# Wide attention, rearranged: high and low halves of a head stacked in 128 rows, two passes per score tile

## The chip, the cores and the metric

The kernel runs on one core of one Trainium2 chip. The metric is the device time of one execution in microseconds. Before the change three runs gave 1510.88, 1514.53 and 1517.61 us; the median is 1514.53 us.

## What is computed

A residual stream `x` of 8 sequences by 256 tokens by 128 features goes through four layers, each a gated attention over a context of the same size and a gated feed-forward part. The layers are of different kinds. The one that matters here is the attention of layer 1 ("wide attention"), with 16 heads of 64 features:

```python
q = layernorm(x) @ w_q                 # (8, 256, 128) @ (128, 1024)
k, v = split(context @ w_kv)           # each (8, 256, 1024), 16 heads of 64
s = (q_h @ k_h.T) * 64 ** -0.5         # 256 x 256 scores per head
x = x + tanh(g) * gate * (softmax(s) @ v_h, heads joined) @ w_out + b_out
```

Queries, keys and scores need more precision than one reduced-precision pass of TensorE gives, so each operand is split into a high part (rounded) and a low part (the rest), and a product is the sum of three: high x high, high x low, low x high.

## The kernel before

**Tiling.** `wide_attention` works through 64 pairs `m` (8 sequences b by 8 pairs p of heads); `n = 2m + s` counts heads. A pair's projection `project(m)` makes, in PSUM bank `QKB`, 128 rows of q (two heads of 64 rows) by 256 tokens in the left half and 128 rows of k in the right half: 6 matmuls of 256 columns, from the split weights and the split tokens (L2633 to L2635 are the three passes of `split_product`). `project_v` makes the values of a sequence in 4 pieces of 3 matmuls of 512 columns.

**Split.** ScalarE's `split(m)` rounds q into `qh` in two instructions of 64 rows, one for each head (L2743, which also multiplies by 0.125), and k into `kh` in one (L2744). VectorE's `split(m)` subtracts: two instructions of 64 rows give `ql` (L2851), one gives `kl` (L2853). `qh` and `ql` hold head s in its own 64 rows and zeros in the other 64 (cleared once, L2860 on VectorE and L2827 on GpSimd), so that a contraction over all 128 rows with the k of both heads gives one head's scores. All these tiles are double-buffered by pair.

**Scores.** `scores(n)` makes 256 x 256 scores of one head in one bank, as two tiles of 128 queries, with three passes each:

```python
pe.matmul(o, qh[:, m % 2, s, q], kh[:, m % 2, :], start=True, stop=False)
pe.matmul(o, qh[:, m % 2, s, q], kl[:, m % 2, :], start=False, stop=False)
i = pe.matmul(o, ql[:, m % 2, s, q], kh[:, m % 2, :], start=False, stop=True)
```

(L2666, L2667, L2668.) Before a pair's first scores TensorE waits for all three low parts of it.

**After the scores.** VectorE takes each row's maximum (L2881); ScalarE takes exponentials with row sums (L2792, two instructions a head); VectorE inverts the sums (L2858) and scales one half of the probabilities (L2888), GpSimd the other (L2836); TensorE turns them (L2677, 4 transposes a head), VectorE (even heads, L2894) or ScalarE (odd heads, L2787) copies them out of PSUM; TensorE multiplies by the values (L2690, 8 matmuls a pair); ScalarE copies the result (L2803). Once a sequence come the output projection (L2700, L2702), the residual, and the layer norm for the next sublayer.

**Order.** Each engine has its own list, written by hand. In iteration m TensorE issues `scores(2m)`, `project(m + 1)`, `turn(2m - 3)`, `pv(m - 3)`, `scores(2m + 1)`, `turn(2m - 2)`, and at some p one `project_v` for the next sequence or the output projection. `project(m + 1)` waits until `split(m)` has read `QKB`. ScalarE begins an iteration with `split(m + 1)`, VectorE has its own after the first maximum of the iteration. Ahead of the loop TensorE issues `project(0)`; the four value projections of the first sequence come after `scores(0)` and `project(1)`, through one bank `VB`, each waiting for ScalarE's copy of the one before (L2750). The weights are split in six pieces, two ahead of `split(0)` and four after it (L2765 on ScalarE, L2867 on VectorE).

**SyncE's queue.** It issues the context loads (`ct`), 17 loads of weights for the next sublayers, and nine transfers that clear `expert_rows`, a table in DRAM of a later sublayer, from a row of zeros (L2627). In the other two kinds of attention of this program SyncE also copies split parts from one SBUF tile to another (`L_q_stack<-L_parts`, L270 and L898: 64 rows read, 8 rows written, 64 KB each).

**The first feed-forward part** (`ffn`, before wide attention) has on SyncE only the loads for the next sublayers (L1590), issued from 192.6 to 197.3 us; the stage ends at about 376 us.

## Time and profile before

| | |
|---|---|
| runs | 1510.88, 1514.53, 1517.61 us |
| profiled execution | 1516.07 us |
| its span | 1514.3 us |
| mean granted TensorE clock | 0.908 of full speed |
| TensorE matmul busy | 1281.2 us (85%) |
| VectorE busy | 1013.5 us (67%) |
| ScalarE busy | 783.4 us (52%) |
| GpSimd busy | 584.9 us (39%) |
| DMA moved | 66.22 MB, 44 GB/s over the span |

The profiled execution is 1.5 us above the median of the runs, and 1.8 us of it lie outside the span. Busy time of matmuls overlaps (they are pipelined), so in the loop of wide attention the distance between two starts says more than a duration. Wide attention lies at about 376 to 741 us of the span. In the tables a line such as L2668 is a line of the kernel before, and PEld are the weight loads of TensorE.

### The profile page before, as it was taken

The numbers are of one execution on the slowest core, as the hardware profiler recorded it, in microseconds if no ns is written. First come the engines' busy times: TensorE is split into PE (matmuls) and PEld (weight loads), VectorE is DVE, ScalarE is ACT, GpSimd is POOL, SyncE is SP. The second block draws the span as 40 slices with busy tenths as digits, with TensorE's granted clock in tenths as the row PEclk, the third lists the DMA queues.
The fourth block names the chain that finished last, engine by engine and source line by source line (L and its number), as shares of the span: only waits on it lengthen the run. The fifth ranks groups of instructions, "written<-read, shape, count | busy, mean of one in ns | idle before, by whom it ended". The sixth has DMA issues, their size and how long they took to land. (4 is left out here: it accounts for less than half of the span.)

```text
span 1514.3 us, 29037 instructions
## 1 busy us (share of the span) xinstructions
PE 1281.2 (85%) x9236; PEld 1046.2 (69%) x9236; DVE 1013.5 (67%) x3176; ACT 783.4 (52%) x1905; POOL 584.9 (39%) x985
## 2 busy tenths in 40 slices
PE   3899878996699999999685888881966899789998
PEld 2777655896588888888584666651855778568886
DVE  5788544355587777778556777852335888487776
ACT  1456543200687777777430545550322556468886
POOL 6477710001254444444355001113325777712222
PEclk9999979898799999999895899975986999799999
DMA  3643020000900000000004652200216643044110
GB/s 72 108 70 57 10 70 1 1 2 9 256 23 5 2 5 5 1 2 2 1 1 57 96 98 42 42 9 23 48 41 102 110 82 40 2 58 84 49 50 14
DMA packets 68198, 66.22 MB, mean 44 GB/s; under 512 B 8769, under 2 KB 55874, under 8 KB 68050
## 3 DMA queue, kind: packets, MB, share of 16 engines
q1 hardware_dynamic: 66290, 60.76, 21.2%
q0 software_dynamic: 1760, 3.61, 1.2%
q8 instruction: 78, 1.28, 0.4%
q14 instruction: 70, 0.57, 0.2%
HBM read 31.36 MB, written 12.58 MB: 29 GB/s over the span
## 5 line engine op out<-in xcount | busy, mean ns | idle before, releaser
L2836 POOL TENSOR_SCALAR L_pn<-L_pn,L_rs 128x256 f32<-128x256 f32 x128 | 138.7, 1083 | 191.8 <-DVE L_rs L2858 189.1
L483 ACT ACTIVATE L_pt<-bank 128x384 f32<-128x384 f32 x256 | 122.3, 491 | 73.6 <-PE bank L353 72.0
L587 POOL TENSOR_SCALAR_AFFINE_SELECT L_pt<-L_pt 128x254 f32<-128x254 f32 x256 | 105.0, 410 | 78.5 <-ACT L_pt L483 77.0
L2792 ACT ACTIVATE L_pn<-bank,L_nm 128x256 f32<-128x256 f32 x256 | 119.3, 474 | 23.2 <-DVE L_nm L2881 23.2
L342 PE MATMUL bank<-L_k_stack,L_q_stack 128*128 128x192 f32 x512 | 123.6, 331 | 8.6 <-DVE L_mx L652 8.6
L2212 DVE TENSOR_TENSOR F_hl<-F_hs,F_hh 128x512 fp32r<-128x512 f32 x128 | 102.1, 824 | 36.0 <-ACT F_hh L2148 35.8
L593 POOL TENSOR_SCALAR_AFFINE_SELECT L_pt<-L_pt 128x254 f32<-128x254 f32 x256 | 104.9, 410 | 0.0
L353 PE MATMUL bank<-L_q_stack,L_k_stack 128*128 128x192 f32 x512 | 100.5, 282 | 4.7 <-DMA L_q_stack<-L_sh 4.5
L1257 DVE TENSOR_REDUCE L_mx<-bank 128x2 f32<-128x512 f32 x128 | 85.0, 679 | 28.9 <-PE bank L954 28.3
L342 PEld LDWEIGHTS bank<-L_k_stack,L_q_stack 128*128 128x128 f32 x512 | 91.7, 210 | 14.1 <-DVE L_mx L652 11.7
L2881 DVE TENSOR_REDUCE L_nm<-bank 128x2 f32<-128x512 f32 x128 | 87.5, 684 | 19.9 <-PE bank L2668 18.7
L656 DVE TENSOR_REDUCE L_mx<-bank 128x2 f32<-128x384 f32 x128 | 70.5, 551 | 38.1 <-PE bank L342 36.5
L1111 ACT ACTIVATE L_pt<-bank 128x512 f32<-128x512 f32 x128 | 74.6, 599 | 39.2 <-PE bank L964 37.8
L2186 POOL TENSOR_TENSOR F_sums<-F_sums 128x512 f32<-128x512 f32 x28 | 38.8, 1385 | 142.1 <-DVE F_sums L2226 142.1
L2666 PE MATMUL bank<-L_kh,L_qh 128*128 128x256 f32 x256 | 83.6, 326 | 6.3 <-DVE L_kl L2853 6.3
L1542 PEld LDWEIGHTS bank<-place_first,F_ht 128*128 128x128 f32 x768 | 87.9, 194 | 0.6
L1542 PE MATMUL bank<-place_first,F_ht 128*128 128x128 f32 x768 | 88.1, 277 | 0.0
L2145 ACT ACTIVATE F_hs<-bank 128x512 f32<-128x512 f32 x128 | 75.9, 593 | 23.1 <-PE bank L2086 22.0
L652 DVE CUSTOM_DVE_ANT_0 L_banded_scores<-bank,window_mask 128x192 bf16<-128x192 f32 x256 | 79.8, 348 | 9.6 <-PE bank L342 8.9
L954 PE MATMUL bank<-L_k_stack,L_q_stack 128*128 128x256 f32 x256 | 67.3, 353 | 22.2 <-DVE L_mx L1257 19.1
L2148 ACT CAST F_hh<-F_hs 128x512 fp32r<-128x512 f32 x128 | 79.5, 621 | 12.2 <-PE bank L2099 1.4
L353 PEld LDWEIGHTS bank<-L_q_stack,L_k_stack 128*128 128x128 f32 x512 | 78.3, 195 | 9.0 <-ACT L_pt L483 3.6
(463 smaller groups left out, 3695.2 us busy)
## 6 DMA issues: line engine op xcount, KB each, us to landing
L_q_stack<-L_parts SPq DMA_DIRECT2D x144, 64.0 KB
L_k_stack<-L_parts SPq DMA_DIRECT2D x144, 64.0 KB
expert_rows<-zrow SPq DMA_DIRECT2D x8, 1024.0 KB, 9.6
F_gb<-gate_rows SPq DMA_DIRECT2D x32, 256.0 KB, 3.9
L_ct<-in_ctxT SPq DMA_DIRECT2D x32, 128.0 KB, 4.9
place_middle<-in_F_W SPq DMA_DIRECT2D x16, 256.0 KB, 5.4
place_last<-in_F_W SPq DMA_DIRECT2D x16, 256.0 KB, 5.1
place_first<-in_F_W SPq DMA_DIRECT2D x9, 256.0 KB
```

The lines of the kernel that those rows point to most:

```text
L342: m = pe.matmul(NPS[n % 2][:, t * W:(t + 1) * W], QS[:, r, h, t * P:(t + 1) * P], KS[:, r, h, lo[t]:lo[t] + W], start=not masked, stop=Tru ...
L353: m = pe.matmul(TPS[n % 2][:, t * W:(t + 1) * W], KS[:, r, h, t * P:(t + 1) * P], QS[:, r, h, lo[t]:lo[t] + W], start=True, stop=True)
L483: act.activation(pt[:, n % PR, :, :], src, ACT.Exp, scale=scale).then_inc(p_ready, 1)
L587: g.affine_select(out=far, in_=far, compare_op=ALU.is_ge, fill=0.0, base=-1, pattern=[[WINDOW, TPB], [-1, P - 1]], channel_multiplier=1).t ...
L593: g.affine_select(out=near, in_=near, compare_op=ALU.is_ge, fill=0.0, base=WINDOW, pattern=[[-WINDOW, TPB], [1, P - 1]], channel_multiplie ...
L1257: v.tensor_reduce(mx[:, u % 2, h, :], NPS[n % 2][:, :].rearrange("p (t n) -> p t n", t=TPB), AX.X, ALU.max).then_inc(max_ready, 1)
L1542: m = pe.matmul(YB[n % 2][:, t * D:(t + 1) * D], ht[:, k % HR, f, t * P:(t + 1) * P], w["W2"][:, (x * FT + f) * D:(x * FT + f + 1) * D], s ...
L2212: v.tensor_tensor(hl[:, n % HRING, :], hs[:, f, :], hh[:, n % HRING, :].bitcast(F32), ALU.subtract).then_inc(hl_ready, 1)
L2666: pe.matmul(o, qh[:, m % 2, s, q], kh[:, m % 2, :], start=True, stop=False)
L2792: act.activation(pn[:, n % 4, t, :], NPS[n % 2][:, t * S:(t + 1) * S], ACT.Exp, bias=nm[:, n % 4, t:t + 1], accum_out=sm[:, n % 4, t:t + 1 ...
L2836: g.tensor_scalar(pn[:, n % 4, 0, :], pn[:, n % 4, 0, :], rs[:, n % 4, 0:1], None, ALU.mult).then_inc(norm0_ready, 1)
L2881: v.tensor_reduce(nm[:, n % 4, :], NPS[n % 2][:, :].rearrange("p (t n) -> p t n", t=TPB), AX.X, ALU.max, negate=True).then_inc(max_ready, 1)
```

## The change

Projections run three pairs ahead (`AHEAD, SLOTS = 3, 4`). ScalarE's split is one copy of 128 x 512 of `QKB` (now k left, q right) into rows 1 and 2 of a tile `parts`; VectorE's split is one subtraction into rows 0 and 3, so that `parts` holds k low, k high, q high, q low. The factor 0.125 moves into the split of `Wq`. SyncE then copies each head into a slot of `stack`: rows 0 to 63 get k low, k high, q high; rows 64 to 127 get k high and q low (their k low is zero, cleared once). A contraction over 128 rows of q (high over low) with k high (twice) is high x high + low x high; with k low over zero it is high x low. So a score tile takes two passes. Each pair needs four such transfers: two of 64 rows by 3 KB, two of 64 rows by 2 x 1 KB, 640 KB in all. The loads for later sublayers are issued two a pair from pair 2 on. The clearing of `expert_rows` moves to SyncE of the first `ffn`, behind its loads. Three projections and all four value projections of the first sequence now come before the first scores.

```diff
@@ -1588,6 +1588,10 @@
             def _(sp):
                 for s, dst, src in next_loads:
                     sp.dma_start(dst, src).then_inc(s, 16)
+                clear = c.zrow[:, 0:D].unsqueeze(1)
+                for start in range(0, NO_ROW + ZERO_ROWS, B * S):
+                    rows = c.rows[start:min(start + B * S, NO_ROW + ZERO_ROWS), :].rearrange("(p t) d -> p t d", p=P)
+                    sp.dma_start(rows, clear.broadcast_to([P, rows.shape[1], D])).then_inc(c.rows_cleared, 16)
 
             @block.scalar
             def _(act):
@@ -2587,14 +2591,16 @@
     ct_in = [ct0, ct1]
     wh_ready, wl_ready, th_ready, tl_ready = (sem(n) for n in ("weights_high", "weights_low", "tokens_high", "tokens_low"))
 
+    AHEAD, SLOTS = 3, 4
+    KL, KH, Q = range(3)
+    stacked = [sem(f"stacked{i}") for i in range(SLOTS)]
+    in_slot = lambda m: (stacked[m % SLOTS], 64 * (m // SLOTS + 1))
     CHUNKS = [("Wq", 0), ("Wk", 0), ("Wv", 0), ("Wv", 1), ("Wq", 1), ("Wk", 1)]
     with ExitStack() as own:
         sb = lambda n, s, d=F32: own.enter_context(nc.sbuf_tensor(pre + n, s, d))
         ct = sb("ct", [P, 2, S])
-        qh = sb("qh", [P, 2, 2, S], F32R)
-        ql = sb("ql", [P, 2, 2, S], F32R)
-        kh = sb("kh", [P, 2, S], F32R)
-        kl = sb("kl", [P, 2, S], F32R)
+        parts = sb("parts", [P, 2, 4, S], F32R)
+        stack = sb("stack", [P, SLOTS, 2, 3, S], F32R)
         split_w = {k: [sb(k + n, [P, H * W64], F32R) for n in ("h", "l")] for k in ("Wq", "Wk", "Wv")}
         tok = [sb("tokens_" + n, [P, 2, 2, S], F32R) for n in ("h", "l")]
         nm = sb("nm", [P, 4, TPB])
@@ -2614,17 +2620,27 @@
         with nc.Block() as block:
             @block.sync
             def _(sp):
-                for b in range(B):
-                    if b >= 2:
-                        sp.wait_ge(tl_ready, 2 * (b - 1))
+                def context(b):
+                    need(sp, tl_ready, 2 * (b - 1))
                     sp.dma_start(ct[:, b % 2, :], c.a["ctxT"][:, b * S:(b + 1) * S]).then_inc(ct_in[b % 2], 16)
-                    if b == 1:
-                        for s, dst, src in next_loads:
+
+                context(0)
+                context(1)
+                for m in range(M):
+                    sp.wait_ge(hi_ready, m + 1)
+                    sp.wait_ge(lo_ready, m + 1)
+                    need(sp, n_ready, 2 * (m - SLOTS + 1))
+                    for s in range(2):
+                        r = slice(W64 * s, W64 * (s + 1))
+                        sp.dma_start(stack[0:W64, m % SLOTS, s, :, :].bitcast(F32),
+                                     parts[r, m % 2, 0:3, :].bitcast(F32)).then_inc(in_slot(m)[0], 16)
+                        sp.dma_start(stack[W64:P, m % SLOTS, s, KH:Q + 1, :].bitcast(F32),
+                                     parts[r, m % 2, 1:4:2, :].bitcast(F32)).then_inc(in_slot(m)[0], 16)
+                    if m >= 2:
+                        for s, dst, src in next_loads[2 * (m - 2):2 * (m - 1)]:
                             sp.dma_start(dst, src).then_inc(s, 16)
-                        clear = c.zrow[:, 0:D].unsqueeze(1)
-                        for start in range(0, NO_ROW + ZERO_ROWS, B * S):
-                            rows = c.rows[start:min(start + B * S, NO_ROW + ZERO_ROWS), :].rearrange("(p t) d -> p t d", p=P)
-                            sp.dma_start(rows, clear.broadcast_to([P, rows.shape[1], D])).then_inc(c.rows_cleared, 16)
+                    if m % NP == NP - 1 and m // NP + 2 < B:
+                        context(m // NP + 2)
 
             @block.tensor
             def _(pe):
@@ -2642,11 +2658,11 @@
 
                 def project(m):
                     b, p = divmod(m, NP)
-                    need(pe, lo_ready, 3 * m)
+                    need(pe, lo_ready, m)
                     wait_split(b, 2 if p < NP // 2 and b == 0 else len(CHUNKS))
                     part = lambda k: [x[:, p * P:(p + 1) * P] for x in split_w[k]]
-                    split_product(QKB[:, 0:S], part("Wq"), [x[:, b % 2, 0, :] for x in tok])
-                    split_product(QKB[:, S:2 * S], part("Wk"), [x[:, b % 2, 1, :] for x in tok]).then_inc(qk_ready, 1)
+                    split_product(QKB[:, 0:S], part("Wk"), [x[:, b % 2, 1, :] for x in tok])
+                    split_product(QKB[:, S:2 * S], part("Wq"), [x[:, b % 2, 0, :] for x in tok]).then_inc(qk_ready, 1)
 
                 def project_v(b, i):
                     t, half = divmod(i, 2)
@@ -2658,14 +2674,16 @@
                 def scores(n):
                     m, s = divmod(n, 2)
                     if s == 0:
-                        pe.wait_ge(lo_ready, 3 * (m + 1))
+                        pe.wait_ge(*in_slot(m))
+                        if m == 0:
+                            pe.wait_ge(zeroed, 1)
                     need(pe, p_ready, 2 * (n - 1))
                     for t in range(TPB):
                         o = NPS[n % 2][:, t * S:(t + 1) * S]
                         q = slice(t * P, (t + 1) * P)
-                        pe.matmul(o, qh[:, m % 2, s, q], kh[:, m % 2, :], start=True, stop=False)
-                        pe.matmul(o, qh[:, m % 2, s, q], kl[:, m % 2, :], start=False, stop=False)
-                        i = pe.matmul(o, ql[:, m % 2, s, q], kh[:, m % 2, :], start=False, stop=True)
+                        both = stack[:, m % SLOTS, s, :, :]
+                        pe.matmul(o, both[:, Q, q], both[:, KH, :], start=True, stop=False)
+                        i = pe.matmul(o, both[:, Q, q], both[:, KL, :], start=False, stop=True)
                     i.then_inc(n_ready, 1)
 
                 def turn(n):
@@ -2711,17 +2729,19 @@
                 for s, all_loads in w["loaded"]:
                     pe.wait_ge(s, all_loads)
                 project(0)
+                project(1)
+                project_v(0, 0)
+                project(2)
+                for i in range(1, 4):
+                    project_v(0, i)
                 for m in range(M + 8):
                     b, p = divmod(m, NP)
                     for s in range(2):
                         n = 2 * m + s
                         if m < M:
                             scores(n)
-                        if s == 0 and m + 1 < M:
-                            project(m + 1)
-                        if m == 0 and s == 0:
-                            for i in range(4):
-                                project_v(0, i)
+                        if s == 0 and m + AHEAD < M:
+                            project(m + AHEAD)
                         if 0 <= n - 3 < 2 * M:
                             turn(n - 3)
                         if s == 0 and 0 <= m - 3 < M:
@@ -2737,11 +2757,9 @@
             def _(act):
                 def split(m):
                     act.wait_ge(qk_ready, m + 1)
-                    need(act, n_ready, 2 * (m - 1))
-                    for s in range(2):
-                        r = slice(W64 * s, W64 * (s + 1))
-                        act.activation(qh[r, m % 2, s, :], QKB[r, 0:S], ACT.Copy, scale=SC).then_inc(hi_ready, 1)
-                    act.copy(kh[:, m % 2, :], QKB[:, S:2 * S]).then_inc(hi_ready, 1)
+                    if m >= 2:
+                        act.wait_ge(*in_slot(m - 2))
+                    act.copy(parts[:, m % 2, 1:3, :].rearrange("p a n -> p (a n)"), QKB[:, :]).then_inc(hi_ready, 1)
 
                 def copy_v(b, i):
                     t, half = divmod(i, 2)
@@ -2762,7 +2780,8 @@
                 def weight_high(n):
                     k, half = CHUNKS[n]
                     cols = slice(half * 512, (half + 1) * 512)
-                    act.copy(split_w[k][0][:, cols], w[k][:, cols]).then_inc(wh_ready, 1)
+                    act.activation(split_w[k][0][:, cols], w[k][:, cols], ACT.Copy,
+                                   scale=SC if k == "Wq" else 1.0).then_inc(wh_ready, 1)
 
                 weight_high(0)
                 weight_high(1)
@@ -2770,16 +2789,22 @@
                 act.activation(g2[:], w["gate"], ACT.Tanh).then_inc(gate_ready, 1)
                 act.wait_ge(gate_ready, 1)
                 act.activation(g2[:], g2[:], ACT.Copy, scale=gate).then_inc(gate_ready, 1)
-                act.wait_ge(zeroed, 2)
                 split(0)
-                for n in range(2, len(CHUNKS)):
-                    weight_high(n)
+                weight_high(2)
+                weight_high(3)
+                split(1)
+                copy_v(0, 0)
+                weight_high(4)
+                weight_high(5)
+                split(2)
+                for i in range(1, 4):
+                    copy_v(0, i)
                 for m in range(M + 8):
                     b, p = divmod(m, NP)
                     for s in range(2):
                         n = 2 * m + s
-                        if s == 0 and m + 1 < M:
-                            split(m + 1)
+                        if s == 0 and m + AHEAD < M:
+                            split(m + AHEAD)
                         if s == 1 and 0 <= n - 4 < 2 * M:
                             k = n - 4
                             act.wait_ge(tr_ready, k + 1)
@@ -2792,9 +2817,6 @@
                                 act.activation(pn[:, n % 4, t, :], NPS[n % 2][:, t * S:(t + 1) * S], ACT.Exp,
                                                bias=nm[:, n % 4, t:t + 1],
                                                accum_out=sm[:, n % 4, t:t + 1]).then_inc(p_ready, 1)
-                        if m == 0 and s == 0:
-                            for i in range(4):
-                                copy_v(0, i)
                         if s == 0 and 0 <= m - 3 < M:
                             k = m - 3
                             act.wait_ge(pv_ready, k + 1)
@@ -2824,7 +2846,6 @@
                     g.tensor_tensor(tok[1][:, b % 2, 1, :], ct[:, b % 2, :], tok[0][:, b % 2, 1, :].bitcast(F32),
                                     ALU.subtract).then_inc(tl_ready, 1)
 
-                g.memset(ql[:].bitcast(F32), 0.0).then_inc(zeroed, 1)
                 token_low(0)
                 for m in range(M + 8):
                     if m % NP == 2 and m // NP + 1 < B:
@@ -2845,34 +2866,37 @@
             @block.vector
             def _(v):
                 def split(m):
-                    v.wait_ge(hi_ready, 3 * (m + 1))
-                    for s in range(2):
-                        r = slice(W64 * s, W64 * (s + 1))
-                        v.scalar_tensor_tensor(ql[r, m % 2, s, :], QKB[r, 0:S], SC, qh[r, m % 2, s, :].bitcast(F32),
-                                               ALU.mult, ALU.subtract).then_inc(lo_ready, 1)
-                    v.tensor_tensor(kl[:, m % 2, :], QKB[:, S:2 * S], kh[:, m % 2, :].bitcast(F32),
-                                    ALU.subtract).then_inc(lo_ready, 1)
+                    v.wait_ge(hi_ready, m + 1)
+                    v.tensor_tensor(parts[:, m % 2, 0:4:3, :], QKB[:, :].rearrange("p (a n) -> p a n", a=2),
+                                    parts[:, m % 2, 1:3, :].bitcast(F32), ALU.subtract).then_inc(lo_ready, 1)
 
                 def recip(n):
                     v.wait_ge(p_ready, 2 * (n + 1))
                     v.reciprocal(rs[:, n % 4, :], sm[:, n % 4, :]).then_inc(rc_ready, 1)
 
-                v.memset(qh[:].bitcast(F32), 0.0).then_inc(zeroed, 1)
+                v.memset(stack[W64:P, :, :, KL, :].bitcast(F32), 0.0).then_inc(zeroed, 1)
                 for s, all_loads in w["loaded"]:
                     v.wait_ge(s, all_loads)
                 def weight_low(n):
                     k, half = CHUNKS[n]
                     cols = slice(half * 512, (half + 1) * 512)
                     v.wait_ge(wh_ready, n + 1)
-                    v.tensor_tensor(split_w[k][1][:, cols], w[k][:, cols], split_w[k][0][:, cols].bitcast(F32),
-                                    ALU.subtract).then_inc(wl_ready, 1)
+                    high = split_w[k][0][:, cols].bitcast(F32)
+                    if k == "Wq":
+                        v.scalar_tensor_tensor(split_w[k][1][:, cols], w[k][:, cols], SC, high, ALU.mult,
+                                               ALU.subtract).then_inc(wl_ready, 1)
+                    else:
+                        v.tensor_tensor(split_w[k][1][:, cols], w[k][:, cols], high, ALU.subtract).then_inc(wl_ready, 1)
 
                 weight_low(0)
                 weight_low(1)
-                v.wait_ge(zeroed, 2)
                 split(0)
-                for n in range(2, len(CHUNKS)):
-                    weight_low(n)
+                weight_low(2)
+                weight_low(3)
+                split(1)
+                weight_low(4)
+                weight_low(5)
+                split(2)
                 for m in range(M + 8):
                     for s in range(2):
                         n = 2 * m + s
@@ -2892,8 +2916,8 @@
                             v.wait_ge(tr_ready, k + 1)
                             need(v, pv_ready, k // 2 - 1)
                             v.tensor_copy(pt[:, k % 4].rearrange("p t n -> p (t n)"), TRS[k % 2][:, :]).then_inc(pt_even, 1)
-                        if s == 0 and m + 1 < M:
-                            split(m + 1)
+                        if s == 0 and m + AHEAD < M:
+                            split(m + AHEAD)
                     if m >= 12 and (m - 12) % NP == 0 and (m - 12) // NP < B:
                         k = (m - 12) // NP
                         v.wait_ge(po_ready, k + 1)
```

## Rows read from the trace of the kernel before

**Rows 1.** Windows of one sequence each; busy us (count) by engine, clock, DMA share, GB/s

```profile
474.00:516.00 42.00, 41.80 (x322) 34.92 (x322) 33.47 (x88) 32.96 (x112) 19.65 (x20) 1.00 0.02 5
```

**Rows 2.** Waits in the loop, 474 to 642 us: total us, times, longest

```profile
DVE L_ql L2851 <- ACT L_kh L2744: 6.1, 28, 0.5
PE bank L2666 <- DVE L_kl L2853: 0.8, 4, 0.2
```

**Rows 3.** Timeline of TensorE in the loop: start us, length us, operation

```profile
559.92 0.28 PE L2667 MATMUL bank<-L_kl,L_qh 128*128 128x256 f32 x1
560.03 0.28 PE L2668 MATMUL bank<-L_kh,L_ql 128*128 128x256 f32 x1
560.15 0.28 PE L2666 MATMUL bank<-L_kh,L_qh 128*128 128x256 f32 x1
...
560.63 0.28 PE L2634 MATMUL bank<-L_tokens_l,L_Wqh 128*128 128x256 f32 x1
560.75 0.28 PE L2635 MATMUL bank<-L_tokens_h,L_Wql 128*128 128x256 f32 x1
...
561.75 1.08 PE L2690 MATMUL bank<-L_pt,L_vv 128*64 128x256 f32 x8
562.77 0.39 PE L2666 MATMUL bank<-L_kh,L_qh 128*128 128x256 f32 x1
...
564.01 0.38 PE L2666 MATMUL bank<-L_kh,L_qh 128*128 128x256 f32 x1
...
568.34 0.38 PE L2666 MATMUL bank<-L_kh,L_qh 128*128 128x256 f32 x1
```

**Rows 4.** Groups of instructions, 474 to 642 us: the third pass of the scores

```profile
L2668 PE MATMUL bank<-L_kh,L_ql 128*128 128x256 f32 x128 | 36.0, 282 | 0.0
```

**Rows 5.** The same groups: what the split costs, and copies of 128 x 512

```profile
L2851 DVE SCALAR_TENSOR_TENSOR L_ql<-bank,L_qh 64x256 fp32r<-64x256 f32 x64 | 27.0, 422 | 7.1 <-ACT L_kh L2744 6.1
...
L2743 ACT ACTIVATE L_qh<-bank 64x256 fp32r<-64x256 f32 x64 | 24.2, 378 | 25.0 <-PE bank L2635 23.1
...
L2894 DVE COPY L_pt<-bank 128x512 f32<-128x512 f32 x32 | 21.9, 683 | 0.0
...
L2853 DVE TENSOR_TENSOR L_kl<-bank,L_kh 128x256 fp32r<-128x256 f32 x32 | 13.6, 424 | 1.0
...
L2744 ACT CAST L_kh<-bank 128x256 fp32r<-128x256 f32 x31 | 11.5, 372 | 0.8
...
L2750 ACT COPY L_vv<-bank 128x512 f32<-128x512 f32 x16 | 9.3, 583 | 0.0
```

**Rows 6.** Timeline of the start of wide attention, 380 to 400 us

```profile
387.94 0.63 PE L2633 MATMUL bank<-L_Wvh,L_tokens_h 128*128 128x512 f32 x1
...
389.38 1.28 ACT L2792 ACT_TABLE_LOAD   x1
...
392.22 0.80 PE L2633 MATMUL bank<-L_Wvh,L_tokens_h 128*128 128x512 f32 x1 [2.79 <-ACT L_vv L2750]
...
398.31 0.42 PE L2666 MATMUL bank<-L_kh,L_qh 128*128 128x256 f32 x1
...
399.59 0.41 PE L2666 MATMUL bank<-L_kh,L_qh 128*128 128x256 f32 x1
```

**Rows 7.** Windows: the clearing alone, stack transfers alone twice, weight loads

```profile
395.00:405.00 10.00, 8.06 (x39) 6.58 (x39) 4.21 (x12) 4.35 (x14) 2.17 (x2) 0.71 1.00 283
888.00:889.00 1.00, 1.00 (x18) 0.42 (x16) 0.76 (x2) 0.74 (x2) 0.00 (x0) 1.00 0.50 68
889.00:890.00 1.00, 1.00 (x11) 0.87 (x8) 0.33 (x1) 0.47 (x2) 0.00 (x0) 1.00 0.60 72
894.00:895.00 1.00, 1.00 (x18) 0.42 (x12) 0.99 (x3) 0.01 (x1) 0.00 (x0) 1.00 0.82 270
```

**Rows 8.** Timeline of SyncE's queue during the stack transfers

```profile
888.29 0.61 SPq L898 DMA_DIRECT2D L_q_stack<-L_parts  x1
888.94 0.61 SPq L898 DMA_DIRECT2D L_k_stack<-L_parts  x1
```


## The prediction

> **What bounds the kernel now.** The page puts TensorE at 85% over the whole span, an average over stages with different limits, so I read the windows of wide attention, one sequence (eight pairs) each [rows 1]. There matmuls are busy for 41.8 of 42.0 us at full clock, VectorE for 33.5, ScalarE for 33.0, GpSimd for under 20, and the DMA engines are all but idle (share 0.02). That is one of six such windows in a row that look alike. The busy time of matmuls overlaps, so it proves little by itself. The list of waits does more: over four sequences TensorE waits 0.8 us for VectorE's low part of k and for nothing else that counts [rows 2]. The timeline then shows the pace [rows 3]: score matmuls of 256 columns start 0.11 and 0.12 us apart, 0.23 us for two, though each is listed with 0.28 us. The group of the third pass holds 128 such matmuls in four sequences, four a pair, with no idle time ahead of them [rows 4]. A pair without values takes 568.34 - 564.01 = 4.33 us; the mean of all is 42 / 8 = 5.25 us, since four of eight pairs also project values and one the output. So TensorE's list is the bound, and each instruction taken out of it is worth its spacing, until something else comes up.
>
> **The passes.** Four matmuls a pair go, over 64 pairs 256. At 0.115 us each that is 29.4 us, all on the path: 0.46 us a pair. The first scores after other work start their second matmul later than 0.12 us; that stays. Projections, transposes and the value products keep their numbers and only change places, three pairs ahead instead of one: nothing.
>
> **The split.** ScalarE now spends 2 x 378 + 372 = 1128 ns a pair on it, VectorE 2 x 422 + 424 = 1268 ns [rows 5]. After, each has one instruction of 128 x 512 out of PSUM. The nearest rows are ScalarE's copy, 583 ns, and VectorE's, 683 ns [rows 5]; VectorE's new one also reads a second operand, as its 128 x 256 does at 424 ns. So ScalarE drops 0.54 us and VectorE 0.58 us a pair. Neither is on the path, so I count nothing. But they are the cover of the first term. A sequence would need 33.0 - 4.4 = 28.6 us of ScalarE and 33.5 - 4.7 = 28.8 us of VectorE, against 42.0 - 3.7 = 38.3 us of TensorE. The short pairs are tighter. TensorE's becomes 4.33 - 0.46 = 3.87 us; ScalarE and VectorE need 3.6 us each by the mean of a sequence, its norms and value copies included. I walked one through, from its first score matmul: scores to 0.57 us, projection to 1.3 and its last result at 1.5, ScalarE's split to 2.1, VectorE's to 2.9. TensorE wants that at the next projection, 3.87 + 0.57 = 4.4 us, so 1.5 us are left; the second head's scores, which start 1.24 us ahead of the next pair now [rows 3], do not need it. What is late next would be the exponentials, wanted two heads later. Before, the same subtraction gated the next scores themselves; now it gates only the next projection. Gain from the waits that go: 0.8 us in four sequences, nothing.
>
> **The transfers.** They are new here, and they are what can go wrong. A pair moves 640 KB (655,360 bytes) from SBUF to SBUF. TensorE's pace of 5.25 - 0.46 = 4.79 us a pair asks for 137 GB/s, the short pairs for 169. No row shows such a transfer. The nearest in kind are the stack copies of the other attention, one window of 1 us each [rows 7]: 68 GB/s at a DMA share of 0.50, 72 at 0.60, with a new one of 64 KB issued every 0.65 us [rows 8] (100 GB/s asked for). Taken as they are, a pair would need 9.4 us; scaled to a full share of 1.00 they are 128 GB/s on average, 5.1 us. The nearest in size are the weight loads, 128 rows wide: 270 GB/s, 2.4 us a pair. I take 3.3 us, nearer to the loads: the share stops near a half while the queue is behind, as if half the engines had nothing to do, and those copies write into 8 rows at a time where the new ones write into 64 rows, in pieces of 1 to 3 KB where those have 1 KB. Then all is hidden, as a projection has three pairs, over 12 us, until it is used. Ends for the range: 2.4 and 9.4 us.
>
> What speaks against the change is a rule of the Trainium skill, page "SBUF — State Buffer", section "Door 1: The DMA port swizzle": 64 partitions reach only half of the ports (196 GB/s measured, 218 at most), and two transfers to the two halves do not add up. By it, as an estimate, a pair takes 3.0 to 3.3 us, and the sum stays as it is; the trace agrees in direction, as the copies into 8 rows reach 68 to 72 GB/s where loads into 128 rows reach 270.
>
> **Queues and waits.** SyncE issues four transfers a pair, 4 x 0.65 = 2.6 us of 3.87, with two small loads of about 0.5 us each at first: 3.6. It waits for scores of four pairs ago, long done. ScalarE now waits, ahead of a split, for the landing of the pair two before; behind it stand the exponentials, for which VectorE, GpSimd and, two heads later, TensorE wait. While a pair lands within 5 us this costs nothing.
>
> **The clearing.** Nine transfers of zeros leave the start of wide attention for the first feed-forward part, behind its loads. They write 8.9 MB at 283 GB/s [rows 7], 31 us, in a longer stage in which SyncE has nothing else to do; nobody waits for them until the third layer. Nothing; bounds 0 and +5 us for engines whose instructions come late while the DMA share is 1.00.
>
> **The start.** Before, the first value piece starts at 387.94 and the second only at 392.22, since ScalarE loads the table for the exponential (1.28 us) and does two of them first; scores(1) starts at 398.31 and scores(2) at 399.59 [rows 6]. After, the value pieces and one more projection come ahead of the first scores, at half clock. By the spacing of the old ones (2.3 us each, bound by matmul, copy, matmul) the last ends near 393.7. Then come scores(0), project(3), the table load and the first exponentials, so scores(2) near 398.8, with one projection more behind it. The next two pairs lose the wait for k low, about 1 us each. Together -2 us; bounds -6 and +4.
>
> **Sum.** 1516.07 (the profiled execution, 1.5 us above the median of the runs) - 29.4 - 2 = 1484.7 us; against the median 1483.1. I say 1484.
>
> **Rivals.** *A vector engine takes over (short pairs).* For it: VectorE and ScalarE have only some 0.3 us to spare in 3.87, and waits between them show already (6.1 us in 28 waits [rows 2]). Against: both lose more than half a microsecond a pair, more than TensorE does. If half the pairs stayed at 4.33 us, 32 x 0.46 = 14.7 us come back: 1499 us.
>
> *The transfers set the pace, but a tolerable one.* For it: the stack copies scaled to a full share. At 5.1 us a pair 64 pairs take 326 us where they now take 336: -10 us and 1506 us; at 4.9 us 1493 us.
>
> *The transfers make it slower.* One mechanism: a slot is not filled when TensorE comes to its scores, ScalarE stands at its split, and the list of every engine follows. It decides from 5.25 us a pair, that is below 125 GB/s. For it: the only rows from SBUF to SBUF never reach 125, and single rows scaled to a full share go down to 120. At 120 GB/s, 5.46 us a pair: 64 x 0.21 = +13 us, 1529 us; at the 100 GB/s that the copies ask for, 6.55 us: +83 us, 1599 us; at 9.4 us +265. Against: the loads at 270 GB/s over the same engines.
>
> *The change doesn't do what it says.* Were a 256-column matmul with 128 live rows dearer than one with half of them zero, the spacing would rise. The projection's passes, with all rows live, start 0.12 us apart (560.63 and 560.75), no more than the scores [rows 3], so hardly.
>
> **Chances.** Forecast 0.68 (1476 to 1492). Vector engines 0.12 (1492 to 1500). Tolerable transfers 0.08 (1492 to 1508). Slower by transfers 0.09 (1522 and up). No effect 0.03. The range 1475 to 1506 takes in the first two and most of the third: 1475 is the sum with the start at its best and 3 us of small waits gone. About 0.5% (7.6 us) is what a measurement of this kernel can tell from no change. Faster 0.86, within 0.5% 0.05, slower 0.09.
>
> **What the profile after would show.** Right: windows of one sequence near 38.3 us with matmuls still busy throughout; no wait of TensorE for the stack; short pairs of 3.87 us; splits of about 600 and 700 ns; DMA share in the loop of 0.5 to 0.9 at 137 GB/s; scores(2) near 399 us or before; the first feed-forward part no longer than now. Wrong: TensorE or ScalarE waiting for a DMA of the stack with share near 1.00 (transfers), TensorE waiting for VectorE's split or ScalarE's exponentials (vector engines), or a loop at 42 us a sequence.

## The result, and the profile after

Four runs of the changed kernel gave 1468.43 to 1475.97 us, median 1472.68, against 1513.97 for the kernel before beside them: a ratio of 0.9725, 95% interval 0.969 to 0.976, a gain of 41 us where 31 were forecast. The direction was right; the time lies 2 us below the range. The profiled execution took 1468.43 us, the fastest of the four, so it flatters the change by 4 us against the median, while the profiled one of before stood 1.5 us above its own. Three later executions (one of before, one of the unchanged kernel after, one of more_bytes below) ran 18 to 73 us longer than the others of their kernel at a lower granted clock, and are left out of the medians below.

From here on times come from the profiles unless a median is named. The page of the kernel after:

```profile
span 1466.7 us, 28591 instructions
...
PE 1235.9 (84%) x8980; PEld 1009.7 (69%) x8980; DVE 978.2 (67%) x3048; ACT 749.1 (51%) x1777; POOL 584.5 (40%) x984
```

TensorE lost 45 us of busy time and is still the bound. The windows of the loop, which answer to [rows 1] and [rows 7]:

```profile
470.00:508.00 38.00, 38.00 (x293) 31.40 (x292) 29.32 (x72) 29.07 (x98) 19.66 (x20) 1.00 0.59 144
...
502.00:503.00 1.00, 1.00 (x10) 0.83 (x11) 0.96 (x5) 0.89 (x2) 0.36 (x2) 1.00 0.98 264
```

Matmuls fill the windows at full clock; VectorE and ScalarE fell to 29.3 and 29.1 us, near the 28.8 and 28.6 worked out. The DMA engines are busy for 0.59 of the time at 144 GB/s, that is 244 GB/s scaled to a full share and 2.7 us a pair where I had taken 3.3. The last row is one microsecond behind four stack transfers, with nothing else in the queue. Some of the waits from 440 to 600 us (total us, times, longest) stand against [rows 2]:

```profile
DVE L_nm L2905 <- PE bank L2686: 14.9, 40, 0.5
PEld bank L2685 <- ACT L_pn L2817: 11.5, 30, 0.4
PEld bank L2708 <- issue: 5.7, 34, 0.2
PEld bank L2685 <- issue: 1.5, 4, 0.4
```

The list of this stretch has no wait for a transfer, and none of a matmul for anything: weight loads wait for ScalarE's exponentials, 0.4 us each, but run beside the matmuls. VectorE now waits for TensorE. A short pair in TensorE's timeline [rows 3]:

```profile
474.69 0.36 PE L2685 MATMUL bank<-L_stack 128*128 128x256 f32 x1
474.89 0.28 PE L2686 MATMUL bank<-L_stack 128*128 128x256 f32 x1
475.01 0.28 PE L2685 MATMUL bank<-L_stack 128*128 128x256 f32 x1
475.13 0.28 PE L2686 MATMUL bank<-L_stack 128*128 128x256 f32 x1
475.25 0.28 PE L2649 MATMUL bank<-L_tokens_h,L_Wkh 128*128 128x256 f32 x1
...
475.84 0.28 PE L2651 MATMUL bank<-L_tokens_h,L_Wql 128*128 128x256 f32 x1
...
477.50 0.39 PE L2685 MATMUL bank<-L_stack 128*128 128x256 f32 x1
...
478.08 0.60 PE L2695 MATMUL bank<-ident,L_pn 128*128 128x128 f32 x4
478.44 0.36 PE L2685 MATMUL bank<-L_stack 128*128 128x256 f32 x1
```

478.44 - 474.69 = 3.75 us, 0.58 below the 4.33 of before and 0.12 below the 3.87 forecast. Two score groups gave 0.50 of it. The last 0.07 are between a pair's last transposes and the next pair's first score matmul, 0.36 us here (478.08 to 478.44) and 0.43 before, where that matmul waited for k low: too short a stall to be listed as a wait. That it is a stall and not a cost of the third pass shows in the order alone (an experiment below), which has three passes and 0.35 us. Two rows of before, then two of order alone:

```profile
436.87 0.60 PE L2677 MATMUL bank<-ident,L_pn 128*128 128x128 f32 x4
437.30 0.38 PE L2666 MATMUL bank<-L_kh,L_qh 128*128 128x256 f32 x1
...
485.51 0.60 PE L2678 MATMUL bank<-ident,L_pn 128*128 128x128 f32 x4
485.86 0.36 PE L2667 MATMUL bank<-L_kh,L_qh 128*128 128x256 f32 x1
```

The splits (groups from 440 to 600 us) cost what their nearest rows said [rows 5]:

```profile
L2870 DVE TENSOR_TENSOR L_parts<-bank,L_parts 128x512 fp32r<-128x512 f32 x35 | 23.9, 681 | 0.0
L2762 ACT CAST L_parts<-bank 128x512 fp32r<-128x512 f32 x34 | 20.0, 588 | 21.0 <-PE bank L2651 19.6
```

And the start, TensorE first, then ScalarE [rows 6]:

```profile
382.96 0.55 PE L2649 MATMUL bank<-L_tokens_h,L_Wkh 128*128 128x256 f32 x1 [6.07 <-POOL L_tokens_l L2846]
...
385.98 0.58 PE L2649 MATMUL bank<-L_tokens_h,L_Wkh 128*128 128x256 f32 x1 [1.40 <-DVE L_parts L2870]
...
389.04 0.58 PE L2649 MATMUL bank<-L_tokens_h,L_Wkh 128*128 128x256 f32 x1
...
394.86 0.40 PE L2651 MATMUL bank<-L_Wvh,L_tokens_l 128*128 128x512 f32 x1
395.10 0.28 PE L2685 MATMUL bank<-L_stack 128*128 128x256 f32 x1
...
399.54 0.55 PE L2685 MATMUL bank<-L_stack 128*128 128x256 f32 x1 [2.62 <-ACT L_pn L2817]
```

```profile
397.08 1.28 ACT L2817 ACT_TABLE_LOAD   x1
398.38 0.47 ACT L2817 ACTIVATE L_pn<-bank,L_nm 128x256 f32<-128x256 f32 x1
```

scores(2) starts at 399.54, as in before, but this execution reached the stage 1.9 us later, and two more projections lie behind it (four, where before had two).

### The profile page after: what moved, and what is told of

The parts are those of the page before. It is cut to its first block and busy times, and to the rows that moved or that the text cites. A ratio compares the mean times of both kernels' runs of the same rounds, so it can differ in the third digit from the quotient of the medians.

```text
span 1466.7 us, 28591 instructions
## 1 busy us (share of the span) xinstructions
PE 1235.9 (84%) x8980; PEld 1009.7 (69%) x8980; DVE 978.2 (67%) x3048; ACT 749.1 (51%) x1777; POOL 584.5 (40%) x984
## 5 line engine op out<-in xcount | busy, mean ns | idle before, releaser
L2216 DVE TENSOR_TENSOR F_hl<-F_hs,F_hh 128x512 fp32r<-128x512 f32 x128 | 102.2, 824 | 35.9 <-ACT F_hh L2152 35.7
L2685 PE MATMUL bank<-L_stack 128*128 128x256 f32 x256 | 77.4, 324 | 2.9 <-ACT L_pn L2817 2.9
```

What stands on the lines that cost most here:

```text
L2216: v.tensor_tensor(hl[:, n % HRING, :], hs[:, f, :], hh[:, n % HRING, :].bitcast(F32), ALU.subtract).then_inc(hl_ready, 1)
```

## The experiments

The program is cut into stages by marks that all kernels have (the last matmul of the first feed-forward part, the last token copy of each attention). "Start" is from the first mark to scores(8), "loop" from there to the end of wide attention; layers 2 and 3 are the next two, whose code the change does not touch. Per pair is the distance between stack transfers of pairs 8 and 56, over 48. One thing moves across the mark: at scores(8) the kernels that project three pairs ahead have made seven projections and before has made five. A projection takes 0.71 us in the loop (475.25 to 475.96), so 1.4 us of what "start" gains and "loop" loses from before to ahead_alone is work in another place.

| profile | wide attention | start | loop | layer 2 | layer 3 | us a pair |
|---|---|---|---|---|---|---|
| before | 366.4 | 39.4 | 327.0 | 55.5 | 227.8 | |
| before_again | 366.6 | | | 55.4 | 227.7 | |
| clear_moved | 366.4 | | | 55.5 | 227.7 | |
| ahead_alone | 366.2 | 43.8 | 322.4 | 55.4 | 226.3 | |
| third_pass | 356.7 | 35.7 | 321.0 | 55.4 | 221.6 | 5.20 |
| after | 329.6 | 35.8 | 293.8 | 55.4 | 221.3 | 4.73 |
| after_again | 329.8 | 36.0 | 293.8 | 55.4 | 221.1 | 4.72 |
| ahead_two | 349.0 | 37.9 | 311.1 | 57.2 | 223.2 | 5.02 |
| ahead_one | 579.2 | | | 55.3 | 220.9 | 8.57 |
| more_bytes | 431.3 | | | 55.4 | 227.4 | 6.27 |
| clear_back | 355.2 | 60.6 | 294.6 | 57.6 | 220.9 | 4.74 |
| early_table | 328.6 | 33.4 | 295.2 | 57.2 | 223.0 | 4.74 |

**The kernel after again**, unchanged, for a narrower interval.

> The changed kernel again, for the size of the whole and for a second profile of the stages that the change does not touch. Theory (the gain lies in wide attention): from the last layer norm ahead of wide attention to its last copy of xnT the stage is 37 us shorter than before, as in the first profile of after (-34.9 minus +1.9), so the kernel gains 35 to 39 us, and the stages after it, which were 12.7 us shorter in the first profile, come out about as long as before. Rival (the change also speeds up later stages): these stages are again more than 8 us shorter and the kernel gains 44 us or more.

1473.38 us, ratio 0.9743 (0.9722 to 0.9764): a gain of 39.3 us by medians, 38.9 by the ratio, and stages down to layer 3 equal to the first profile's within 0.2 us. Wide attention gave the expected 37 us. The stages behind it, expected as long as before, were shorter again: 762.2 us, against 773.3 in the first profile of before and 769.5 in the second. 1473.38 us is what the others are compared with.

**Clearing moved, alone** (edit of the kernel before):

```diff
@@ wide attention, sync, and ffn, sync, behind its loads
-                            sp.dma_start(rows, clear.broadcast_to([P, rows.shape[1], D])).then_inc(c.rows_cleared, 16)
+                    sp.dma_start(rows, clear.broadcast_to([P, rows.shape[1], D])).then_inc(c.rows_cleared, 16)
```

> The kernel before with only the clearing of the expert rows moved to the first feed-forward part. Theory: no more than 1 us either way, since nobody waits for it there or here. Rival: part of the surplus comes from it, 3 us or more faster, and then from the start of wide attention (first value pieces and first pairs shorter) or from the later stages.

1513.70 us, ratio 1.0006 (0.9995 to 1.0016), wide attention as before: nothing, by itself, as expected.

**Order alone**: the kernel before with four buffers, the new order ahead of the loop, and old splits into old tiles, with three passes.

```diff
+    AHEAD, SLOTS = 3, 4
-        qh = sb("qh", [P, 2, 2, S], F32R)
+        qh = sb("qh", [P, SLOTS, 2, S], F32R)
...
-                        if s == 0 and m + 1 < M:
-                            project(m + 1)
+                        if s == 0 and m + AHEAD < M:
+                            project(m + AHEAD)
```

> The kernel before with only the order changed: projections three pairs ahead (four buffers for the split parts), three projections and the four value pieces ahead of the first scores. Theory: it takes away the waits for the low part of k that the order caused, 0.07 us in short pairs and about 0.35 us once a sequence where ScalarE rounds the tokens, and some at the start: 5 to 9 us faster than before, a sequence at 41.2 to 41.5 us in place of 42.0. Rival (order brings nothing in the loop, as I predicted, since TensorE waited only 0.8 us in four sequences): 2 us or less, all of it at the start.

1511.75 us, ratio 0.9985 (0.9968 to 1.0003). The total is what the rival said, under 2 us, but not its mechanism, as it hides two terms of opposite sign: the start takes 4.4 us more, the loop 4.6 us less. Without the two projections that changed sides (1.4 us) that is 3.0 more and 3.2 less. The 3.2 are waits: a sequence in the middle of the loop takes 41.77 us in place of 42.23, with the same instructions. So the loop did hold waits worth having. They were paid for at the start: with old splits, three projections through one bank are 4.3 us apart (383.84, 388.22, 392.51), where the merged split makes it 3.0 (382.96, 385.98, 389.04).

**A third pass kept**: the kernel after, with the product with k low added twice, so the scores count that part double.

```diff
-                        i = pe.matmul(o, both[:, Q, q], both[:, KL, :], start=False, stop=True)
+                        pe.matmul(o, both[:, Q, q], both[:, KL, :], start=False, stop=False)
+                        i = pe.matmul(o, both[:, Q, q], both[:, KL, :], start=False, stop=True)
```

> The changed kernel with the k-low pass of the scores done twice, so three passes again (the product with k low counts twice in the output). Theory: a score matmul of 256 columns is worth its spacing in the list of TensorE, 0.12 us; 256 of them cost 30 to 32 us against the changed kernel, and a sequence takes 38.0 + 3.9 us less what was waiting. Rival (the passes were partly hidden and the order of the work brings the rest): 25 us or less, with the kernel 16 us or more faster than before even with three passes. By the theory it stays 5 to 10 us faster than before.

1496.73 us, ratio 0.9906 (0.9878 to 0.9933). The pass alone is worth 23.4 us in medians, 24.7 by the ratios, and 27.0 us of wide attention in the profiles, where I expected 30 to 32. The kernel is some 16 us faster than before with three passes still in it, so the times are those of the rival: the passes do not bring it all. All of the 27 lie in the loop: 27.2 over 60 pairs is 0.45 us a pair, 0.113 us a matmul. The start did not change, though it has fewer matmuls. Against order alone, wide attention is 9.5 us shorter with as many matmuls: 8.1 at the start, 1.4 in the loop. Between these two kernels lie the merged split, the stack, the moved clearing and the spread loads. The spacing of the projections speaks for the split, and the clearing was worth nothing in the kernel before; but no run takes these four apart.

**One pair ahead instead of three** (AHEAD = 1, and of the projections only project(0) ahead of the loop), and **two** (AHEAD = 2, project(0) and project(1) ahead of the loop):

```diff
-    AHEAD, SLOTS = 3, 4
+    AHEAD, SLOTS = 1, 4
```

> The changed kernel with projections only one pair ahead, as before the change, and one projection ahead of the first scores. Theory: the way from a projection to a filled slot is then on the path: projection 0.7, rounding 0.7, subtraction 0.8, four transfers issued 2.4 and the last landed 3.0, with the scores ahead of it 8.2 to 8.6 us a pair where the loop now takes 4.7: some 220 to 250 us slower than the changed kernel. Rival (the transfers are short enough to hide behind the pair in any case): less than 30 us.

> The changed kernel with projections two pairs ahead. The same way of some 8 us stands against two pairs, 7.5 us where they are short and 8.9 us with values. Theory: nearly hidden, 0 to 12 us slower than the changed kernel, with waits of TensorE for the stack in the short pairs only. Rival (a third pair of distance is needed because landing times stretch to 5 us and more under load): 20 us or more.

One ahead: 1730.72 us, ratio 1.1452 (1.1427 to 1.1477), 257 us above after, a little more than the 220 to 250 that I expected. TensorE and then SyncE in its loop show the chain of a pair:

```profile
560.09 0.41 PE L2651 MATMUL bank<-L_tokens_h,L_Wql 128*128 128x256 f32 x1
...
566.74 0.38 PE L2685 MATMUL bank<-L_stack 128*128 128x256 f32 x1 [1.85 <-DMA L_stack<-L_parts]
```

```profile
561.92 0.48 SPq L2635 DMA_DIRECT2D L_stack<-L_parts  x1
562.44 0.60 SPq L2637 DMA_DIRECT2D L_stack<-L_parts  x1
563.08 0.61 SPq L2635 DMA_DIRECT2D L_stack<-L_parts  x1
563.73 0.60 SPq L2637 DMA_DIRECT2D L_stack<-L_parts  x1
```

From the projection's last matmul at 560.09 to the scores that it feeds 6.65 us pass: splits and signals to 561.92, four issues to 563.73, and 3.0 us until TensorE goes on. In a short pair of after the projection's last matmul starts 1.15 us behind the pair's own first (475.84 and 474.69), so one ahead leaves 3.75 - 1.15 = 2.6 us for the 6.65, two leave 6.35 and three 10.1. One must stall at every pair; two fall short by 0.3 us in the short pairs. Two ahead gave 1488.63 us, ratio 0.9834 (0.9810 to 0.9857), 15.3 us above after by medians and 19.3 in wide attention of the profiles, more than the 0 to 12 that I expected and near the rival's 20. Its waits for the stack from 440 to 600 us:

```profile
PEld bank L2685 <- DMA L_stack<-L_parts: 9.6, 12, 1.7
PE bank L2685 <- DMA L_stack<-L_parts: 6.2, 8, 1.5
```

So the change needs its third pair ahead: with it no such wait is left in that stretch.

**More bytes**: three more transfers a pair, 256 KB each, from `parts` into a spare tile that nothing reads (two of 64 rows, one of 128 rows); 1408 KB a pair where the change has 640.

```diff
+        spare = sb("spare", [P, SLOTS, 6, S])
...
+                    for r, into, part in ((slice(0, W64), slice(0, 4), slice(0, 4)), (slice(W64, P), slice(0, 4), slice(0, 4)),
+                                          (slice(0, P), slice(4, 6), slice(0, 2))):
+                        sp.dma_start(spare[r, m % SLOTS, into, :],
+                                     parts[r, m % 2, part, :].bitcast(F32)).then_inc(in_slot(m)[0], 16)
```

> The changed kernel with three more transfers a pair (64 rows by 4 KB twice, 128 rows by 2 KB, into a tile that nobody reads), so 1408 KB a pair in place of 640 KB. It looks for the point from which the transfers decide. Windows of 1 us of after show 264 GB/s at a share of 0.98. Theory (rate at full share about 264 GB/s, so 640 KB need 2.5 us of a pair): a pair takes 1.44 MB / 264 GB/s = 5.5 us, the DMA share in the loop is near 1.00, and the kernel is 45 to 55 us slower than the changed one. Rival (128 GB/s at full share, as I scaled it from the other stack copies): 11.3 us a pair and over 400 us slower.

1576.60 us, ratio 1.0409 (1.0376 to 1.0441), 103 us above after, twice what the theory said and a quarter of the rival's. The window:

```profile
470.00:600.00 130.00, 112.84 (x789) 90.03 (x790) 78.13 (x190) 74.89 (x250) 51.40 (x53) 0.94 1.04 237
```

The engines move 237 GB/s at a full share, the 128-row transfer included, not the 264 of that one microsecond, and a pair takes 6.27 us, near 1,441,792 bytes / 237 GB/s = 6.1 us. SyncE spends about 4.6 us of it on seven issues, so the bytes bind, not the queue. What chokes first is the wait that I had named, ScalarE's split behind the landing of the pair two before. Its waits for these transfers from 440 to 600 us:

```profile
ACT L_parts L2767 <- DMA L_spare<-L_parts: 60.4, 23, 3.7
DVE L_parts L2875 <- ACT L_parts L2767: 53.1, 23, 3.9
```

At 237 GB/s the 640 KB of the change take 2.8 us of 4.73: the transfers of the change have a margin.

**Clearing put back** from the feed-forward part, ahead of the stack transfers:

```diff
                 context(0)
                 context(1)
+                clear = c.zrow[:, 0:D].unsqueeze(1)
+                for start in range(0, NO_ROW + ZERO_ROWS, B * S):
...
```

> The kernel after, but the nine clearing transfers are back in SyncE's queue of wide attention, behind the two context loads and so ahead of the first stack transfers. Theory: before the change they hurt nobody because nothing that TensorE waits for stood behind them; now the stack transfers do. In the kernel after their issue took 31.6 us of SyncE's queue, so issued from about the start of the stage the first stack transfers leave some 12 to 18 us later than now and scores(0) with them; once past, the loop is unchanged: 12 to 18 us slower than the kernel after, 1486 to 1492 us. Rival: the queue issues ahead of the engines that move the bytes, and the new transfers only share the bandwidth: within 3 us of the kernel after, 1474 to 1477 us.

1498.49 us, ratio 0.992 (0.989 to 0.995), 25.1 us above after, more than the theory's 12 to 18. SyncE's queue, then ScalarE:

```profile
376.12 28.80 SPq L2628 DMA_DIRECT2D expert_rows<-zrow  x9
405.03 1.47 SPq L2635 DMA_DIRECT2D L_stack<-L_parts  x1
```

```profile
412.55 0.59 ACT L2762 CAST L_parts<-bank 128x512 fp32r<-128x512 f32 x1 [24.66 <-DMA L_stack<-L_parts]
```

The nine issues hold the queue for 28.8 us; split(2) waits 24.66 us for pair 0 to land, and every engine behind it. scores(8) comes 24.8 us later, and the loop is 0.8 us longer. A step worth nothing alone is worth 25 us beside the transfers: it keeps them off the start. Without it the change would still have gained 15 us.

**The table loaded early**: the kernel after, with one more exponential of a single column.

```diff
                 act.activation(g2[:], g2[:], ACT.Copy, scale=gate).then_inc(gate_ready, 1)
+                act.activation(warm[:], c.mhalf[:, 0:1], ACT.Exp)
                 split(0)
```

> The kernel after with one more ScalarE instruction, an exponential of a single column, ahead of split(0): the exponential's table is then loaded while ScalarE waits for the first projection, not between scores(0) and the first exponentials, where TensorE stood idle for 2.6 us and then ran at half clock. Theory: scores(2) starts 1.3 us earlier and the stretch at half clock after it shrinks or goes; 1.3 to 4 us faster than the kernel after, 1470 to 1473 us. Rival: the load delays split(0) and with it all the projections, and nothing or 1 us is lost: 1474 to 1475 us.

1475.24 us, ratio 0.9761 (0.9742 to 0.9780): no gain over after, whose interval it overlaps. The start did what was expected. The window from 399 us, first of this kernel, then of after_again:

```profile
399.00:404.00 5.00, 3.70 (x28) 3.35 (x29) 4.30 (x11) 4.05 (x15) 3.85 (x5) 1.00 0.73 184
```

```profile
399.00:404.00 5.00, 5.00 (x28) 4.64 (x27) 3.66 (x9) 3.65 (x13) 2.93 (x3) 0.59 0.54 133
```

The clock stays at 1.00, and scores(8) starts 2.4 to 2.6 us earlier. But its loop took 1.4 us more, and layers 2 and 3, in unchanged code, 1.8 more each. The 1.4 us are one stall: pair 9 takes 5.19 us, where it takes 3.75 to 3.82 in the two profiles of after. ScalarE and TensorE there:

```profile
432.13 0.59 ACT L2763 CAST L_parts<-bank 128x512 fp32r<-128x512 f32 x1 [1.95 <-DMA L_stack<-L_parts]
...
433.78 0.36 PE L2686 MATMUL bank<-L_stack 128*128 128x256 f32 x1 [1.19 <-ACT L_pn L2819]
```

It is the wait that the prediction named: ScalarE's split stands behind a transfer, the exponentials behind the split, and TensorE behind them. None of these versions beat the kernel after.

**The kernel before again**, for its layer 3.

> The kernel before once more, for a second profile of the stages that the change does not touch. In the profiles so far the end of the third layer's attention (from its last row maximum to its last copy of xnT) took 32.2 us in two kernels (before, clearing moved) with TensorE's granted clock down to 0.50 in it, and 27.7 us in four (after twice, third pass, ahead alone) with full clock. Theory (the place of the work against the clock's falls decides, and it is fixed by what runs ahead of it): 32 us again, wide attention 366.4 us again. Rival (it is chance, and the change has no part in it): about 27.7 us, or another value.

1515.31 us in one run, span 1513.6. Layer 3 takes 227.7 us as in the first profile, and its end 32.3, as the theory said. Three windows near the end of its stage, and three of the kernel after, in which the same code ends:

```profile
1007.20:1012.20 5.00, 3.82 (x29) 2.57 (x19) 2.97 (x12) 4.38 (x10) 0.40 (x1) 0.89 0.01 3
1012.20:1017.20 5.00, 4.16 (x29) 2.47 (x33) 1.31 (x5) 2.18 (x5) 2.05 (x2) 0.50 0.08 26
1017.20:1022.20 5.00, 3.42 (x21) 1.28 (x17) 1.81 (x13) 0.74 (x2) 0.00 (x0) 0.50 0.00 2
```

```profile
962.30:967.30 5.00, 3.37 (x35) 2.45 (x35) 2.99 (x13) 3.58 (x9) 0.94 (x2) 1.00 0.02 3
967.30:972.30 5.00, 3.64 (x33) 2.33 (x32) 3.01 (x12) 3.63 (x8) 0.65 (x1) 1.00 0.00 0
972.30:977.30 5.00, 2.83 (x29) 1.45 (x26) 2.38 (x14) 2.35 (x5) 1.38 (x2) 1.00 0.09 28
```

From the last row maximum of layer 3 to its end the kernel before takes 32.3 us at a granted clock of 0.50 for the last 15, the kernel after 27.7 at 1.00 until its last 5 us (0.64 there). That is 4.6 of the 6.5 us that layer 3 lost between the two profiles; the other 1.9 lie in its loop.

## Why the prediction was right or wrong

**The sum by its terms.** From clearing moved over order alone (each an edit of the kernel before) and the third pass kept to the kernel after, wide attention goes 366.4, 366.2, 356.7, 329.7 us in the profiles, 36.7 in all, and the medians 1513.70, 1511.75, 1496.73, 1473.38, 40.3 in all. The two projections that changed sides are taken back here.

| step | forecast | wide attention in the profiles |
|---|---|---|
| passes | -29.4 | -27.2, all in the loop |
| waits that go | nothing | -3.2 in the loop, by the order |
| split, stack | nothing | -1.4 in the loop |
| start | -2 | -5.1 (order +3.0, split and what came with it -8.1) |
| transfers, clearing | nothing | nothing seen |
| other layers | nothing | not wide attention: layer 3 -6.5 in the profiles |

**Passes: right, slightly too large.** I charged all 64 pairs. The first four run while other things bound the start; over 60 pairs at 0.113 us a matmul the loop gives 27.2 us.

**The waits: the step that failed.** I wrote "0.8 us in four sequences, nothing". The list of waits did not show the small stalls: 0.07 us in each short pair were not in it, nor what a token pair lost when ScalarE's rounding of tokens delayed the old split (such a pair took 4.68 us before and 3.75 after, of which the passes are 0.46). Order alone showed 3.2 us of waits in the loop, the step to the merged split 1.4 more, 4.6 us in all where the sum has nothing. Signs of it were there: VectorE's 28 waits of 6.1 us in [rows 2] sat in the chain ahead of the next pair's scores, and the timeline of before has the late first score matmul (437.30 above).

**The start: right sign, too small.** I counted on value pieces at half clock, 2.3 us apart and bound by copies. They came 1.65 us apart (392.64 and 394.29), at full clock, and the projections 3.0. The same two microseconds of before and of after:

```profile
394.00:396.00 2.00, 1.46 (x3) 0.83 (x3) 0.00 (x0) 0.49 (x1) 0.00 (x0) 0.50 0.99 289
394.00:396.00 2.00, 1.71 (x11) 1.58 (x12) 0.23 (x1) 0.82 (x2) 0.00 (x0) 1.00 0.85 219
```

With order alone the pieces stay 2.32 us apart (396.12 and 398.44) at a granted clock of 0.50. TensorE had been busy there for 2.93 of the 4 us from 388 to 392, and for 3.85 of the same 4 us in the kernel after, ahead of the clock's rise at 392. The prediction also counted one projection more ahead of scores(2), and there are two. The -6 end of my bounds held the -5.1.

**Transfers and queues: right.** 3.3 us a pair taken, 2.7 to 2.8 measured at a full share, and the choice against the 68 to 72 GB/s rows [rows 7] held; which of its reasons (rows written, size of a piece, a queue that is behind) decides, no run shows. The Trainium skill, page "SBUF — State Buffer", section "Door 1: The DMA port swizzle", has transfers of 64 partitions measured at 196 GB/s and at most at about 218. In the section "Can I just issue two DMAs to hit both halves?" it has two transfers, one to each half of the partitions, at only 6% more than one. This trace does not bear that out for these copies: 264 GB/s in a microsecond with such transfers alone, 244 scaled to a full share over a loop. The sum would have been the same either way. The cover was smaller than I wrote: not "over 12 us" but 10.1 in short pairs, against a need of 6.65.

**Clearing: right number, wrong reading.** It was costed as a step by itself. With the transfers in the kernel the move is worth 25 us.

**The rest of the program: not in the sum.** The profiles differ by 47.6 us, the medians by 41.3 and 39.3. Of the 47.6, 36.7 lie in wide attention, 6.5 in layer 3 and 6.3 behind it; ahead of wide attention after took 1.9 more. 3.7 of the 6.3 are gone when before_again is taken for before. The profiled executions of after have layer 3 at 221 us, where before, before_again and clear_moved have 227.7. How often unprofiled executions do so is not known, since only the profile shows stages; the runs of after range from 1467 to 1476 us, at a mean granted clock from 0.919 down to 0.908. Wide attention's 36.7 us alone give 1514.5 - 36.7 = 1477.8, inside the range. So two things failed: the sum was 5 us short in wide attention, by the waits and the start, and the rest of the program was put at nothing. What carried the median out of the range is the remaining 2 to 5 us elsewhere, of which the clock in layer 3 is a part that is seen. Why it falls in one kernel and not in the other is open. The order of the stages' lengths does not explain it: ahead_alone has wide attention as long as before and 226.3 us in layer 3 (with an end of 27.7 us as in after), clear_back 355.2 and 220.9.

**Rivals.** None came true in the kernel after. Vector engines have weight-load waits of 0.4 us each to show and cost no matmul a listed wait. The mechanism of the transfer rivals showed once, in the stall of early_table. More bytes made the transfer rivals real at 6.27 us a pair, more than twice the bytes of the change.

## What to carry to other kernels

A list of waits has a floor: where an engine is full, compare spacing in the timeline (the last operation ahead of a suspected wait to the first behind it) before a removed wait is costed at nothing. When operands take a detour over a transfer, measure the chain from producer to consumer (here 6.65 us), add how far into its iteration the producer stands (1.15 us), and divide by the shortest iteration (3.75 us): 2.08, so the distance ahead must be three. One less cost 15 us, two less 257. And cost a moved transfer together with what would stand behind it in its queue: alone it was worth nothing, with the new transfers 25 us.

## What the hardware showed that was not expected

Unchanged code ran at another granted clock from one kernel to the next, and at the same in both profiles of the two kernels that were profiled twice. Layer 3 took 220.9 to 227.8 us in twelve profiles, repeating within 0.2 us for these two, and layer 2 55.3 to 55.5 or 57.2 to 57.6. A gain of 2.4 us at the start of one stage (early_table) came with 1.4 us more in its loop, a single stall behind a transfer, and 1.8 more in each of the two layers after it; whether the earlier start caused them was not shown. And transfers from SBUF to SBUF between 64 rows, in pieces of 1 to 3 KB, ran at 264 GB/s in one microsecond and at 244 scaled to a full share (237 over 130 us with 4 KB pieces and a 128-row transfer beside them), close to the 270 of loads into 128 rows, where the copies into 8 rows show 68 to 72 GB/s [rows 7].
